# Channel attention and the second router as one pipeline over eight units of 512 tokens

### Which function is being tuned?

```python
x = L0_attn_a_x                                     # 4 x 1024 x 128, fp32
x = x + _L0_attn_a_ref(_layernorm(x, axis=-1), ...) # causal attention, 16 heads
x = x + _L0_ffn_ref(_layernorm(x, axis=-1), ...)    # 8 experts, each takes its best 512 of 4096 tokens
x = x + _L0_attn_b_ref(_layernorm(x, axis=-1), ...) # channel attention, below
x = x + _L0_ffn_ref(_layernorm(x, axis=-1), ...)    # the same experts again
...
q = mp_linear(query, w_q, gain).reshape(B, S, num_heads, hd).transpose(0, 2, 1, 3)
k = mp_linear(query, w_k, gain).reshape(B, S, num_heads, hd).transpose(0, 2, 1, 3)
v = mp_linear(query, w_v, gain).reshape(B, S, num_heads, hd).transpose(0, 2, 1, 3)
q = mp_normalize(q, axis=(3,))       # x / (EPS + sqrt(mean of squares over 8 channels))
k = mp_normalize(k, axis=(3,))
scores = jnp.einsum('bnsh,bnsk->bnhk', q, k / np.sqrt(S))   # 8 x 8 per head, summed over 1024 tokens
attn = jax.nn.softmax(scores, axis=3)
o = jnp.einsum('bnhk,bnsk->bnsh', attn, v)
out = mp_linear(o, w_o, gain)
return (res * (1.0 - t) + out * t) / np.sqrt((1 - t) ** 2 + t ** 2)
...
scores = (x_flat @ Wg.T).T                          # the router of _L0_ffn_ref
top_vals, token_idx = jax.lax.top_k(scores, capacity)
```

### Which lines change?

Three stages become one loop over 15 slots, written out on TensorE, VectorE and ScalarE. Slot s holds queries and keys of unit s, the channel scores of unit s-1, mixing and adding to X of unit s-4, normalizing of unit s-5, its turning for the router in slot s-6 (counted by unit), and the router's product in slot s-7. Softmax and mixer are done per batch, in narrow steps. The new variances are taken per batch. Queries are copied unscaled by ScalarE; the keys alone are scaled, by one over the product of both norms. The turned tokens are kept once, and read from there by both products, so that the second copy and the copying back fall away. One PSUM bank serves both turnings, another the small products and the mixed unit. X comes back in eight loads in place of four, and both kinds of stores are issued batch by batch.

In the diff, `SLOTS` is 15, `LATE` 0, `B_LN` 4. Of the lines taken out, those of GpSimd and of VectorE's key pass are shown.

```diff
+                    for b in range(B):
+                        store_xn(f, (2 * b, 2 * b + 1))
+                        store_x(1, (b,))
...
+                    for u in range(2 * B):
+                        sp.dma_start(X[:, 4 * u:4 * u + 4, :], tokens(accs[0])[:, 4 * u:4 * u + 4, :]).then_inc(x2_in[u], 16)
...
-            gp.wait_ge(ln_ok, 5)
-            centre_and_scale(0, 0).then_inc(bx_ok, 1)
-            centre_and_scale(1, 4).then_inc(bx_ok, 1)
-            gp.wait_ge(ln_ok, 6)
-            with gp.Fori(1, B) as b:
-                link.enter(b - 1, 2)
-                for h in range(2):
-                    gp.wait_ge(bt_ps, b * 2 + h - 1)
-                    centre_and_scale(h, b * 8 + 4 * h).then_inc(bx_ok, 1)
-            link.leave(B - 1)
+            for u in range(2 * B):
+                gp.wait_ge(ln_ok, B_LN + (1 if u == 0 else 2 if u < 4 else 3))
+                reached(gp, bt_ps, u - 1)
+                centre_and_scale(u % 2, 4 * u).then_inc(bx_ok, 1)
...
-            stats_of(x2_in, range(1))
-            variances(4, 3 * B + 1, 0, KB)
-            stats_of(x2_in, range(1, B))
-            variances(5, 4 * B, KB, NB)
-            with dve.Fori(0, B) as b:
-                for h in range(2):
-                    dve.wait_ge(sq_ok, b * 2 + h + 1)
-                    dve.tensor_reduce(ss[h][:], sq[h][:].rearrange("p (n d) -> p n d", d=DH), AX.X, ALU.add).then_inc(ss_ok, 1)
-                    dve.wait_ge(sds_ok, b * 2 + h + 1)
-                    dve.tensor_scalar(ss[h][:], sd[h][:], EPS_MP, None, ALU.add).then_inc(bl, 1)
-                    dve.wait_ge(bl, b * 4 + 2 * h + 1)
-                    dve.reciprocal(sd[h][:], ss[h][:]).then_inc(bl, 1)
-                    dve.wait_ge(bl, b * 4 + 2 * h + 2)
-                    dve.tensor_tensor(qkn[h][:].rearrange("p n s (k d) -> p (n s k) d", d=DH),
-                                      ps[:, 2 + 2 * h:4 + 2 * h, :].rearrange("p a (k d) -> p (a k) d", d=DH),
-                                      sd[h][:].rearrange("p (n o) -> p n o", o=1).broadcast_to([P, P, DH]),
-                                      ALU.mult).then_inc(qkn_ok, 1)
...
+            def stats_of_unit(u):
+                dve.wait_ge(x2_in[u], 16)
+                token_stats(4 * u, 4)
+            def sums(u):
+                dve.wait_ge(sq_ok, u + 1)
+                dve.tensor_reduce(ss[u % 2][:], sq[u % 2][:].rearrange("p (n d) -> p n d", d=DH), AX.X, ALU.add).then_inc(ss_ok, 1)
+            def scaled_keys(u):
+                h = u % 2
+                dve.wait_ge(sds_ok, u + 1)
+                link(dve.tensor_scalar(knorm[:], sd[h][:, :, 1, :], EPS_MP, None, ALU.add))
+                link(dve.scalar_tensor_tensor(qknorm[:], sd[h][:, :, 0, :], EPS_MP, knorm[:], ALU.add, ALU.mult))
+                link(dve.reciprocal(qkrec[:], qknorm[:]))
+                keys = ps[:, 2 + 2 * h:4 + 2 * h, :].rearrange("p a (m s k d) -> p (a m) s k d", m=2, s=2, d=DH)[:, :, 1]
+                dve.tensor_tensor(qkn[h][:, :, 1, :].rearrange("p n (k d) -> p n k d", d=DH), keys,
+                                  qkrec[:].rearrange("p n (k o) -> p n k o", o=1).broadcast_to([P, 4, H, DH]),
+                                  ALU.mult).then_inc(qkn_ok, 1)
+            def row_maximum(b):
+                dve.wait_ge(cs_ps, 2 * b + 2)
+                link(dve.tensor_tensor(cm[:, b, :], ps[:, 6, b * P:(b + 1) * P], blockmask[:], ALU.add))
+                link(dve.tensor_reduce(cn[:, b:b + 1], cm[:, b, :], AX.X, ALU.max, negate=True))
+                dve.tensor_scalar(cb[:, b:b + 1], cn[:, b:b + 1], S ** -0.5, None, ALU.mult).then_inc(cm_ok, 1)
+            def shares(b):
+                dve.wait_ge(ce_ok, b + 1)
+                link(dve.reciprocal(cr[:, b:b + 1], cs[:, b:b + 1]))
+                dve.tensor_scalar(ca[:, b, :], ce[:, b, :], cr[:, b:b + 1], None, ALU.mult).then_inc(ca_ok, 1)
+            def mixer(b):
+                dve.wait_ge(c_ps, b + 1)
+                dve.scalar_tensor_tensor(cp[:, b, :], ident[:], 0.5 ** 0.5, ps[:, 1, 0:P], ALU.mult, ALU.add).then_inc(cp_ok, 1)
+            def add_mixed(u):
+                dve.wait_ge(bo_ps, u + 1)
+                xs = X[:, 4 * u:4 * u + 4, :].rearrange("p n c -> p (n c)")
+                dve.tensor_tensor(xs, xs, ps[:, 1, :], ALU.add).then_inc(b_ok, 1)
+                dve.wait_ge(b_ok, u + 1)
+                token_stats(4 * u, 4)
+            def new_variances(b):
+                variances(B_LN + 3 + b, STATS + 10 + 2 * b, KB * b, KB * b + KB)
+            STATS = 3 * B
+            stats_of_unit(0)
+            variances(B_LN, STATS + 1, 0, 4)
+            for u in range(1, 4):
+                stats_of_unit(u)
+            variances(B_LN + 1, STATS + 4, 4, 16)
+            for s in range(SLOTS):
+                tail = s > 2 * B
+                if s % 2 == 1 and 3 <= s and not tail:
+                    shares((s - 3) // 2)
+                if s % 2 == 0 and 4 <= s <= 2 * B + 2:
+                    mixer((s - 4) // 2)
+                if 4 <= s < 4 + 2 * B:
+                    add_mixed(s - 4)
+                if s == 2 * B + 1:
+                    shares(B - 1)
+                if s % 2 == 1 and 5 <= s < 5 + 2 * B:
+                    new_variances((s - 5) // 2)
+                if LATE + 5 <= s < 5 + 2 * B:
+                    if s == LATE + 5:
+                        reached(dve, fs[1].x_ok, fs[1].x_ok_0 + LATE)
+                    if s % 2 == 1:
+                        dve.wait_ge(ln_ok, B_LN + 4 + (s - 5) // 2)
+                    normalize(1, (s - 5,))
+                if s < 2 * B:
+                    sums(s)
+                    if s < 2:
+                        stats_of_unit(4 + 2 * s)
+                        stats_of_unit(5 + 2 * s)
+                    scaled_keys(s)
+                    if s == 1:
+                        variances(B_LN + 2, STATS + 8, 16, NB)
+                if s % 2 == 0 and 2 <= s <= 2 * B:
+                    row_maximum((s - 2) // 2)
...
+            def keep_turned(u):
+                act.wait_ge(bt_ps, u + 1)
+                act.activation(xt_all[:, u, :], ps[:, 0, :], ACT.Copy).then_inc(bt_sb, 1)
+            def queries_and_squares(u):
+                h = u % 2
+                act.wait_ge(bqk_ps, u + 1)
+                reached(act, cs_ps, u - 1)
+                act.activation(qkn[h][:, :, 0, :],
+                               ps[:, 2 + 2 * h:4 + 2 * h, :].rearrange("p a (m s c) -> p (a m) s c", m=2, s=2)[:, :, 0], ACT.Copy)
                 act.activation(sq[h][:].rearrange("p (a n) -> p a n", a=2), ps[:, 2 + 2 * h:4 + 2 * h, :], ACT.Square).then_inc(sq_ok, 1)
...
+            def norms(u):
+                act.wait_ge(ss_ok, u + 1)
+                act.activation(sd[u % 2][:].rearrange("p n s k -> p (n s k)"), ss[u % 2][:], ACT.Sqrt, scale=1.0 / DH).then_inc(sds_ok, 1)
+            def exponentials(b):
+                act.wait_ge(cm_ok, b + 1)
+                act.activation(ce[:, b, :], cm[:, b, :], ACT.Exp, bias=cb[:, b:b + 1], scale=S ** -0.5,
+                               accum_out=cs[:, b:b + 1]).then_inc(ce_ok, 1)
+            def through_output(b):
+                act.wait_ge(m1_ps, b + 1)
+                act.activation(m1[:, b, :], ps[:, 1, 0:P], ACT.Copy, scale=0.5 ** 0.5).then_inc(m1_ok, 1)
+            deviations(B_LN, 0, 4)
+            keep_turned(0)
+            deviations(B_LN + 1, 4, 16)
+            for s in range(SLOTS):
+                if s + 1 < 2 * B:
+                    keep_turned(s + 1)
+                if s % 2 == 1 and 5 <= s < 5 + 2 * B:
+                    b = (s - 5) // 2
+                    deviations(B_LN + 3 + b, KB * b, KB * b + KB)
+                if s < 2 * B:
+                    queries_and_squares(s)
+                    if s % 2 == 1 and s >= 3:
+                        through_output((s - 3) // 2)
+                    norms(s)
+                    if s == 1:
+                        deviations(B_LN + 2, 16, NB)
+                if s == 2 * B + 1:
+                    through_output(B - 1)
+                if 6 <= s < 6 + 2 * B:
+                    turned(1, (s - 6,))
+                if s % 2 == 0 and 2 <= s <= 2 * B:
+                    exponentials((s - 2) // 2)
...
+            def turn_first(u):
+                pe.wait_ge(bx_ok, u + 1)
+                for n in range(4):
+                    ins = pe.transpose(ps[:, 0, n * P:(n + 1) * P], xn[u % 2][:, n, :], ident[:])
+                ins.then_inc(bt_ps, 1)
+            def queries_and_keys(u):
+                h = u % 2
                 pe.wait_ge(bt_sb, u + 1)
                 reached(pe, qkn_ok, u - 1)
                 for n in range(4):
...
+                    ins = pe.matmul(ps[:, 2 + 2 * h + n // 2, (n % 2) * 2 * P:(n % 2 + 1) * 2 * P], xt_all[:, u, n * P:(n + 1) * P],
                                     wbT[:, 0:2, :].rearrange("p k n -> p (k n)"), start=True, stop=True)
                 ins.then_inc(bqk_ps, 1)
...
+            def channel_scores(u):
```

(157 more changed lines are left out.)

### Where does the old version spend its time?

How to read it: one execution, slowest core, us unless ns; L and a number is a source line. 1 busy time by engine, 2 the same in 40 slices (tenths; PEclk the granted TensorE clock), 3 DMA queues, 4 the chain that set the end, 5 groups by cost and what they waited for, 6 DMA issues and landing times. The chain is left out here.

```text
span 1003.1 us, 16680 instructions
## 1 busy us (share of the span) xinstructions
PE 699.8 (70%) x5712; PEld 382.0 (38%) x5712; DVE 682.0 (68%) x1907; ACT 432.4 (43%) x657; POOL 356.5 (36%) x528
## 2 busy tenths in 40 slices
PE   5619899998999889998976534887237562168870
PEld 3414343444443433334314323555126451045540
DVE  6629799997999789998924677553048477866420
ACT  3610677774777667776773210232224331002320
POOL 6761322223222322222221003587652000065874
PEclk9955899997999999999989556899759686579986
DMA  4740111122011201121005551244240033013432
GB/s 119 175 105 22 34 44 44 45 69 66 24 44 59 73 27 45 44 91 45 13 12 153 169 176 33 48 88 73 27 91 1 0 95 105 0 41 60 89 50 24
DMA packets 65424, 63.28 MB, mean 63 GB/s; under 512 B 7994, under 2 KB 54084, under 8 KB 65348
## 3 DMA queue, kind: packets, MB, share of 16 engines
q1 hardware_dynamic: 54084, 53.89, 18.0%
q0 software_dynamic: 11264, 8.40, 6.2%
HBM read 35.40 MB, written 26.48 MB: 62 GB/s over the span
## 5 line engine op out<-in xcount | busy, mean ns | idle before, releaser
L847 DVE TENSOR_REDUCE blockmax<-ps 128x4 f32<-128x512 f32 x576 | 359.3, 682 | 58.0 <-PE ps L1353 32.8
L1187 ACT ACTIVATE probs<-ps 128x1024 f32<-128x1024 f32 (+3 forms) x384 | 291.9, 808 | 159.8 <-PE ps L1389 153.3
L1353 PE MATMUL ps<-ka,qa 48*128 48x256 bf16 (+3 forms) x960 | 202.9, 308 | 26.1 <-DMA ka<-k_dram 13.9
L556 POOL TENSOR_SCALAR_AFFINE_SELECT probs<-probs 128x512 f32<-128x512 f32 x128 | 81.0, 634 | 276.7 <-ACT probs L1187 272.5
L1405 PE MATMUL ps<-probs,vaug 128*32 128x512 f32 (+3 forms) x1536 | 168.6, 511 | 12.2 <-ACT probs L1187 5.8
L1389 PE MATMUL ps<-qa,ka 51*128 51x512 bf16 (+3 forms) x768 | 151.3, 337 | 1.8 <-ACT probs L1187 1.4
L723 POOL DMA_INDIRECT probs<-xn_dram,idx x64 | 62.0, 968 | 202.9 <-DVE idx L1031 115.1
L1353 PEld LDWEIGHTS ps<-ka,qa 48*128 48x128 bf16 x960 | 82.2, 97 | 47.5 <-DVE blockmax L847 31.3
L1357 PE MATMUL ps<-halves_cut,halves_id 64*128 64x128 bf16 x512 | 99.4, 227 | 0.0
L1389 PEld LDWEIGHTS ps<-qa,ka 51*128 51x128 bf16 x768 | 47.1, 94 | 135.5 <-ACT probs L1187 108.1
L1359 PE MATMUL ps<-halves_cut,halves_id 64*128 64x64 bf16 x512 | 88.2, 195 | 0.0
(11 more groups left out here) (247 smaller groups left out, 1033.4 us busy)
## 6 DMA issues: line engine op xcount, KB each, us to landing
o_dram<-osum SPq DMA_DIRECT2D x16, 256.0 KB, 2.0
xn_dram<-probs SPq DMA_DIRECT2D x16, 256.0 KB, 2.5
q_dram<-split SPq DMA_DIRECT2D x32, 96.0 KB, 1.8
k_dram<-split SPq DMA_DIRECT2D x32, 96.0 KB, 1.9
qa<-q_dram SPq DMA_DIRECT2D x32, 96.0 KB
ka<-k_dram SPq DMA_DIRECT2D x32, 96.0 KB
V<-wp_dram SPq DMA_DIRECT2D x8, 384.0 KB, 3.1
AO<-wp_dram SPq DMA_DIRECT2D x8, 384.0 KB
```

What stands on the lines that cost most here:

```text
L556: return gp.affine_select(out=out, in_=out, pattern=pattern, base=base, channel_multiplier=mult, compare_op=op, fill=fill)
L847: dve.tensor_reduce(blockmax[c][:, maxima_at(c, n):maxima_at(c, n) + 4], bank.rearrange("p (k c) -> p k c", k=4), AX.X, ALU.max).then_inc( ...
L1187: act.activation(probs[t % NP][:, 2 * pr:2 * pr + 2, off:512], ps[:, 2 * pr:2 * pr + 2, off:512], ACT.Exp, scale=SCALE).then_inc(exp_ok, 1)
L1353: ins = pe.matmul(bank[:, at * P:(at + k) * P], qa[par][mine, jp, qb * P:(qb + 1) * P], ka[par][mine, jp, kb * P:(kb + k) * P], start=True ...
```

### How fast was the old version?

| what | value |
|---|---|
| median of 3 runs | 1010.73 us |
| the profiled execution, its own time | 1004.86 us |
| its span, first to last instruction | 1003.1 us |
| PE, DVE, ACT, POOL busy over the span | 70%, 68%, 43%, 36% |
| mean granted TensorE clock | 0.851 of full speed |
| X loaded back, from | 731.91 us |
| first sum of squares | 749.29 us |
| the eight sums of squares start apart, mean of (780.23 - 749.29) / 7 | 4.42 us |
| TensorE mixes one unit | 1.15 us |
| last scaled queries and keys end | 784.3 us |
| the mixers are ready | 796.3 us |
| the router's scores are read, from | 830.59 us |

### Faster or slower?

Slower: a run takes 1.2% more time than it did.

The kernel takes 1020.49 us (median of 4 runs, 1016.44 to 1024.16); before it took 1010.07 us (median of 4, 1007.28 to 1010.83). The ratio is 1.0118, 95% interval 1.0073 to 1.0163. Run again beside other runs of before, without any edit, it gave 1.0126 (1.0072 to 1.0179). The quotient of the two medians is 1.0103, inside that interval. So the kernel is slower, by 1.0 to 1.2%.

What follows compares the result with a forecast made beforehand. One chain through all engines, in four non-overlapping channel-attention stages, was taken as the bound. Slots to last keys near 809 us plus about 24 us put scores near 833 instead of 830.6, hence 1012 us, range 1004 to 1019.

Steps and rivals of the forecast that it cites:

- slower as the likeliest side: Whole kernel: slower by over 0.2% at chance 0.42, against 0.33 for faster and 0.25 for within 0.2%.
- the durations of mixing and projection: Even slots: TensorE mixes in 1.2 us, then projects the next unit in 1.9, within about 9.4 us per slot.
- The sum had three parts: Rewritten stretch: first sum at 749.8 us, eight slots to last keys near 809, then about 24 us to scores.
- The step from 833 to 1012 us: End of kernel: scores ready near 833 us instead of 830.6, whole kernel put at 1012 us.
- the pipeline gives VectorE nothing to win: Overlapped stages: the 12.0, 18.2 and 16.5 us moved under others are VectorE's own work and cost it the same.
- waits as much as before: Rewritten stages: VectorE's waiting stays as large as before and only moves to other places.
- The dependence inside the slot: Even slots: mixer, mixing, projection, copy and squares, then VectorE's sums run in series, about 9.4 us; odd slots about 8.9.
- The start: Start of the pipeline's slots: four plain slots were put from 749.8 to 772 us.
- The cheaper key pass: Key pass: fewer ScalarE copies and half the reciprocal and scaling take VectorE from 4.4 to about 3.2 us per unit.
- The named way to the other side: Full slots: engines run ahead, filling half of some 13 us idle VectorE time; scores near 825, kernel 1005 us.

### Why was the prediction wrong?

The forecast was 1012 us, range 1004 to 1019, with slower as the likeliest side. The side was right; the time, 1020.49 us, is above the range. By a slot is meant one turn of the new loop over the eight units, and by the stretch the time from the first statistics on X to the router's scores; other times than the kernel's own are of one profiled execution each.

- **Main cause of the slowdown: TensorE's half clock, brought on by the pipeline's waits, where mixing and projection stand in series ahead of VectorE's next work.** With 51 products of zeros put into TensorE's waits, and nothing else changed, the granted clock from the first sum of squares to the scores is 1.00 in place of 0.75, the stretch takes 97.1 us in place of 107.1 (104.0 in a second execution), and the kernel 1005.29 us, 1.0002 times before, in place of 1.0118 to 1.0126. So 7 to 10 of the 9 to 13 us lost in that stretch are the clock. The Trainium skill, TensorE: Matmul & The Clock Gate, in "Part 1: The HAM clock gate (the "warmup" mystery)", says that the array's default state is the throttled one and that activity releases it; these traces agree, with a granted clock of 1.00 where the waits were filled and 0.76 and 0.74 where they were not.
- **The step that failed: the durations of mixing and projection.** The prediction put 1.2 and 1.9 us for them in each slot of the pipeline, read where the old key pass ran at a granted clock of 0.98 and the mixing at its settled pace. In the pipeline they took 2.08 and 3.62 us in two of the four full slots, in series and with VectorE waiting; at the end the last two router products and the last turning took near double as well. The sum had three parts: 13.8 us to the first sum, 59.2 to the last keys, 24 to the scores. They took 15.3, 63.7 and 28.2, together 10.3 us over. With the clock at 1.00 they took 15.3, 58.9 and 22.9: the two parts after the first sum then come out near the forecast, a little short, and the total of 97.1 meets its 97 by some luck, as the first part is 1.5 us over. It was a sum for a clock that the change took away. The step from 833 to 1012 us is rough too: 2.4 us on top of before's 1010.7 make 1013.
- **That the pipeline gives VectorE nothing to win was right.** VectorE was busy 64.5 us in the stretch before and 64.3 after. That it "waits as much as before" was wrong as measured, 42.9 us idle in place of 30.1, and nearly right with the waits filled, 32.6. The pipeline's work after the first sum then takes 81.8 us (58.9 + 22.9), where the four stages took 81.3 (35.0 + 46.3, the latter at a clock of 0.75).
- **The dependence inside the slot was right, and it is what makes the half clock dear.** With the projection issued ahead of mixing, the waits of 3.36 and 2.35 us ahead of a unit's sums disappear. At a clock held at 1.00 that is worth 2.5 us (97.1 to 94.5). Without the added products the same edit alone takes the stretch to 97.3 us and the kernel to 1004.57 us (0.9987 times before), as much as filling the waits does. From first sum to last keys it takes 56.4 us at a clock of 0.85, and with the waits filled too 56.3 at 1.00: in this order the low clock costs nothing there, though one projection still took 3.25 us. The two causes are not additive; either edit alone undoes the kernel's loss.
- **The start was put too early by 1.6 us.** The first sum was expected at 749.8 and came at 751.4; before it came at 749.3. The first variances now cover one unit in place of two, so the second unit waits for another round: POOL starts it at 743.03 in place of 741.46. ScalarE also copies queries before it squares. This is 2.0 us of the loss in all. The kernel with the old stages and the new arithmetic has this copy and the old variances, and takes 13.8 us to its first sum, against 13.3 before and 15.3 in the pipeline: about 0.5 us is the copy, 1.5 the variances.
- **The cheaper key pass** was put at 3.2 us of VectorE for a unit in place of 4.4. The 4.4 was the distance between units, waits included; VectorE's own work was 3.7 us a unit (29.76 over eight). Kept in the old stages the new arithmetic brings it to 3.0 and frees 5.5 us in all, but shortens the pass by 1.9 us only, 35.0 to 33.1, and the kernel measures 1.0008 times before: VectorE then waits for ScalarE's square, and that for TensorE's projection.
- **The named way to the other side**, engines running ahead of each other until the scores come near 825 and the kernel takes 1005 us, did not come about. It needed a stretch of 89 us; even with order and clock both mended it is 94.5, as before, and the kernel takes 1003.28 us, 0.9950 times before (0.9924 to 0.9975).
- **Not tested: ScalarE's table loads.** The pipeline mixes exponentials and roots, and ScalarE loads its tables eight times in the stretch, at 1.28 us each, where the stages loaded them twice. In the traces of after nearly all of this falls into ScalarE's waits, and VectorE loses about 0.2 us to it; no run left the loads out.

### What carries over to other kernels?

Before stages are folded into one pipeline, check the granted clock of the stage whose durations are used, and ask whether TensorE will still be fed in the new one: here a chain of short products with waits between them ran in part at half pace, and VectorE stood through the doubled products. Inside a slot, issue what needs nothing from the slow engine ahead of what waits for it; here that alone did as much as holding the clock. If VectorE's busy time in the stretch is the same before and after, only its idle time can be won, so list those waits one by one.

### What did the hardware show beyond what was expected?

- Products of zeros held the granted clock at 1.00 for 82 us: 24.5 us of them in the stretch shortened it by 10.1 us (6.9 against a second execution).
- With two pieces on TensorE reordered, and the same instructions on every engine, the granted clock after the first sum was 0.86, against 0.75 and 0.83 in two executions of the kernel in its first order. How much of the rise is the reordering's and how much is chance stays open.
- One kernel's stretch took 107.1 us in one execution and 104.0 in another, with the half clock in the same slots but of another length.
